# A recommendation tower on one core: the first turn's loads, copies and look-ups in another order

### Which function is being tuned?

```python
e = jnp.stack([tbl_f[ids[:, f]] for f in range(26)], axis=1)      # 2048 x 26 x 128
all_vecs = jnp.concatenate([dense[:, None, :], e], axis=1)         # 2048 x 27 x 128
inter = jnp.einsum('bnd,bmd->bnm', all_vecs, all_vecs)
rows, cols = np.triu_indices(27, k=1)
z = jnp.concatenate([dense, inter[:, rows, cols]], axis=1)
h = jnp.concatenate([z, dense], axis=1)                            # 2048 x 607
h = jnp.maximum(h @ W_top1 + b_top1, 0.0)                          # 512
h = jnp.maximum(h @ W_top2 + b_top2, 0.0)                          # 256
y = h @ W_top3                                                     # 2048 x 1
```

### What was edited?

The loads of tables 8 and 9 wait for the first tile's gram, and the ids of group (1, 1) are loaded ahead of them. The constants of `pairs_lo` and `pairs_hi` are copied by ScalarE from two smaller fills of VectorE. On TensorE the second tile's transposes go one or two at a time between the parts of the first gram, the two halves of look-up (1, 0) go around the first part of the second gram, and `tile_pairs(0, 0)` ahead of its last two parts. ScalarE raises tables 8 and 9 after `keep_pairs(0, 0)`. VectorE makes the selections (1, 1), lowers the pairs of tile 0 and picks the products of tile 1 ahead of `split_weights`.

```diff
--- before.py
+++ after.py
@@ -337,11 +337,14 @@
                 sp.dma_start(w1p[lo:hi, :, :], w1_source[lo:hi, :, :]).then_inc(weights_in, 16)
             sp.dma_start(w2s[:, :, :], w2.rearrange("(c k) n -> k c n", k=P)).then_inc(weights_in, 16)
             sp.dma_start(cols[:, :], columns[:, :]).then_inc(weights_in, 16)
+            ids_to_ring(1, 1)
+
+            sp.wait_ge(gram_made, 1)
             for m in range(8, NMT):
                 table_to_low(m)
             for turn in range(1, TURNS):
                 for g in looked_up_in(turn):
-                    if turn > 1 or g > 0:
+                    if turn > 1 or g > 1:
                         ids_to_ring(turn, g)
                     if g == 1:
                         dense_in_place(turn)
@@ -525,17 +528,21 @@
             look_ups(0)
             n = len(groups_in(0))
             gram(0, 0, 0)
+            transpose_group(0, n)
             gram(0, 0, 1)
-            transpose_group(0, n)
             transpose_group(0, n + 1)
             gram(0, 0, 2)
+            transpose_group(0, n + 2)
+            transpose_group(0, n + 3)
             gram(0, 0, 3)
-            for k in range(n + 2, 2 * n):
-                transpose_group(0, k)
-            look_up(1, 0)
-            for part in range(4):
-                gram(0, 1, part)
+            transpose_group(0, n + 4)
+            look_up_one(1, 0, 0)
+            gram(0, 1, 0)
+            look_up_one(1, 0, 1)
+            gram(0, 1, 1)
             tile_pairs(0, 0)
+            gram(0, 1, 2)
+            gram(0, 1, 3)
             pe.wait_ge(ones_ready, 2)
             for turn in range(1, TURNS - 1):
                 if turn == 1:
@@ -611,6 +618,13 @@
                         nc.scalar.copy(bank, table_hi[m][:, :, :].rearrange("p c d -> p (c d)")[:, part].bitcast(fp32)
                                        ).then_inc(high_copied, 1)
 
+            def ones_and_zeros():
+                act.wait_ge(constant_made, 2)
+                for n, pairs in enumerate((pairs_lo, pairs_hi)):
+                    constant = gram_b[0:K1, n * UB:(n + 1) * UB].rearrange("p (o b) -> p o b", o=1)
+                    nc.scalar.copy(pairs[:, :, :], constant.broadcast_to([K1, NC, UB])).then_inc(ones_ready, 1)
+                act.wait_ge(ones_ready, 2)
+
             def raise_weights():
                 act.wait_ge(weights_in, 6 * 16)
                 nc.scalar.copy(w1p_hi[:, :, :], w1p[:, :, :]).then_inc(weights_hi, 1)
@@ -702,6 +716,7 @@
             for k in range(2, len(groups_in(0))):
                 keep_group(0, k)
             keep_dense(0)
+            ones_and_zeros()
             n = len(groups_in(0))
             keep_group(0, n)
             keep_group(0, n + 1)
@@ -709,12 +724,11 @@
             for k in range(n + 2, 2 * n):
                 keep_group(0, k)
             raise_weights()
+            keep_dense(1)
+            keep_looked_up(1, 0)
+            keep_pairs(0, 0)
             raise_table(8)
             raise_table(9)
-            keep_dense(1)
-            keep_looked_up(1, 0)
-            act.wait_ge(ones_ready, 2)
-            keep_pairs(0, 0)
             for turn in range(1, TURNS - 1):
                 keep_look_ups(turn)
                 n = len(groups_in(turn))
@@ -756,12 +770,8 @@
                                       ).then_inc(row_no_ready, 1)
 
             def ones_and_zeros():
-                for n, pairs in enumerate((pairs_lo, pairs_hi)):
-                    nc.vector.memset(gram_b[0:K1, 0:NC * UB], float(n)).then_inc(constant_made, 1)
-                    dve.wait_ge(constant_made, n + 1)
-                    nc.vector.tensor_copy(pairs[:, :, :], gram_b[0:K1, 0:NC * UB].rearrange("p (c b) -> p c b", b=UB)
-                                          ).then_inc(ones_ready, 1)
-                    dve.wait_ge(ones_ready, n + 1)
+                for n in range(2):
+                    nc.vector.memset(gram_b[0:K1, n * UB:(n + 1) * UB], float(n)).then_inc(constant_made, 1)
 
             def split_table(m):
                 dve.wait_ge(hi_ready, m + 1)
@@ -851,13 +861,14 @@
                 split_table(2 * group + 1)
             ones_and_zeros()
             make_selection(1, 0)
+            dve.wait_ge(ones_ready, 2)
             pick_products(0, 0)
             lower_dense(0)
             sum_weights()
+            make_selection(1, 1)
+            lower_pairs(0, 0)
+            pick_products(0, 1)
             split_weights()
-            make_selection(1, 1)
-            pick_products(0, 1)
-            lower_pairs(0, 0)
             for turn in range(1, TURNS):
                 make_selection(turn, 2)
                 lower_pairs(turn, -1)
```

### What does the profiler show before the change?

How to read it: one execution, slowest core, us unless ns; L and a number is a source line. 1 busy time by engine, 2 the same in 40 slices (tenths; PEclk the granted TensorE clock), 3 DMA queues, 4 the chain that set the end, 5 groups by cost and what they waited for, 6 DMA issues and landing times.

```text
span 376.8 us, 13800 instructions
## 1 busy us (share of the span) xinstructions
PE 338.4 (90%) x6302; PEld 311.7 (83%) x6302; DVE 257.2 (68%) x258; ACT 120.3 (32%) x201; POOL 261.8 (69%) x280
## 2 busy tenths in 40 slices
PE   0665767999999998999999999999999998999896
PEld 0665657998889987899989989898989997898795
DVE  3998839997759937594659937792869925851431
ACT  3676336222223240234223240423132330422212
POOL 6777778777777777777777777777777777776000
PEclk9999969999999999999999999999999999999999
DMA  6999953431423325232533325232433223121000
GB/s 186 247 243 243 216 143 107 107 83 51 127 80 85 79 57 136 71 79 54 123 86 80 83 58 131 75 78 57 122 85 93 68 76 104 52 56 52 4 3 0
DMA packets 18080, 36.55 MB, mean 97 GB/s; under 512 B 5638, under 2 KB 7310, under 8 KB 18022
## 3 DMA queue, kind: packets, MB, share of 16 engines
q0 software_dynamic: 8704, 17.84, 19.1%
q1 hardware_dynamic: 9302, 17.82, 18.6%
q10 hardware_dynamic: 16, 0.01, 0.0%
HBM read 35.64 MB, written 0.01 MB: 95 GB/s over the span
## 4 chain that ended last, share of the span: by engine, by line
PE 83%; DMA 6%; ACT 4%; issue 4%; DVE 2%; SPq 1%; ACTq 0%; DVEq 0%
PE vec_ps L391 20%; PE vec_ps L393 18%; PE gram_ps L423 13%; PE h_ps L439 8%; PE vec_ps L408 7%; PE h_ps L440 6%; PE h_ps L441 6%; DMA table_raw<-tbl 6%; PE h_ps L502 2%; ACT vecs L636 2%; PE vec_ps L433 1%; PE h_ps L497 1%; ACT vecs L652 1%; ACT table_hi L603 1%; DVE select L788 1%
## 5 line engine op out<-in xcount | busy, mean ns | idle before, releaser
L366 POOL DMA_INDIRECT rows<-tbl,index x272 | 260.9, 959 | 84.0 <-issue 81.4
L788 DVE TENSOR_TENSOR select<-ids,row_ps 125x1024 fp32r<-125x1024 int32 (+1 forms) x144 | 178.6, 1299 | 3.7 <-DMA ids<-ids_matrix 3.7
L391 PE MATMUL vec_ps<-select,table_hi 125*128 125x256 f32 x624 | 158.1, 293 | 21.4 <-DVE table_lo L771 15.9
L393 PE MATMUL vec_ps<-select,table_lo 125*128 125x256 f32 x624 | 153.8, 284 | 1.2 <-issue 1.2
L391 PEld LDWEIGHTS vec_ps<-select,table_hi 125*128 125x128 f32 x624 | 119.5, 192 | 27.5 <-issue 20.8
L393 PEld LDWEIGHTS vec_ps<-select,table_lo 125*128 125x128 f32 x624 | 120.3, 193 | 1.4 <-issue 1.4
L423 PE MATMUL gram_ps<-vecs 128*27 128x27 f32 x4096 | 54.3, 194 | 10.8 <-issue 7.6
L423 PEld LDWEIGHTS gram_ps<-vecs 128*27 128x27 f32 x4096 | 44.7, 105 | 23.0 <-issue 12.4
L636 ACT COPY vecs<-vec_ps 128x512 f32<-128x512 f32 x36 | 29.2, 811 | 96.0 <-PE vec_ps L393 96.0
L839 DVE STREAM_TRANSPOSE gram_b<-gram_ps 128x864 f32<-128x864 f32 x16 | 17.3, 1081 | 45.8 <-PE gram_ps L423 45.8
L652 ACT COPY vecs<-vec_ps 128x512 f32<-128x512 f32 (+1 forms) x69 | 41.7, 657 | 12.3 <-PE vec_ps L408 12.3
(11 more groups left out here) (67 smaller groups left out, 280.3 us busy)
## 6 DMA issues: line engine op xcount, KB each, us to landing
ids<-ids_matrix SPq DMA_DIRECT2D x36, 240.0 KB
rows<-tbl,index POOLq DMA_INDIRECT x272, 2.6
table_raw<-tbl SPq DMA_DIRECT2D x6, 480.0 KB
table_raw<-tbl SPq DMA_DIRECT2D x4, 600.0 KB
dense_t<-dense_by_dim SPq DMA_DIRECT2D x8, 128.0 KB
w1p<-w_pairs SPq DMA_DIRECT2D x1, 672.0 KB
ids<-ids_matrix SPq DMA_DIRECT2D x36, 10.0 KB
w2s<-w SPq DMA_DIRECT2D x1, 512.0 KB
```

Source lines behind the costliest of these rows:

```text
L366: nc.gpsimd.indirect_dma_start(out=rows[r][:, v * D:(v + 1) * D], out_offset=None, in_=gather_tables[v][:, :], in_offset=bass.IndirectOffs ...
L391: nc.tensor.matmul(half, table_hi[m][:, c, :], chosen, start=c == 0 and i == 0, stop=False, skip_group_check=True)
L393: last = nc.tensor.matmul(half, table_lo[m][:, c, :], chosen, start=False, stop=c == STEPS[group] - 1, skip_group_check=True)
L788: nc.vector.tensor_tensor(select[:, k % SELECT_RING, 0:half, :], ids[slot][:, i:i + 1, :].broadcast_to([KV, half, UB]), numbers, ALU.is_eq ...
```

### What were the times without the change?

| | |
|---|---|
| Time, median of 3 runs | 378.13 us (377.44 to 381.71) |
| Profiled execution | 378.57 us, span 376.8 us |
| Busy, share of the span | TensorE 90%, VectorE 68%, ScalarE 32%, GpSimd 69% |
| Chain that ended last | TensorE 83%, DMA 6%, ScalarE 4% |
| TensorE from 44.0 to 47.8 us | busy 3.38 of 3.80 us, DMA share 0.99 |
| TensorE from 64.3 to 70.0 us | busy 4.54 of 5.70 us, one idle stretch of 1.16 us in look-up (1, 1) |
| VectorE from 65.0 to 80.0 us | busy 14.97 of 15.00 us |
| VectorE from 91.0 to 110.0 us | busy 10.31 of 19.00 us |

### What did the forecast say?

TensorE was taken to set the time; look-up (1, 1) going on 1.5 us later plus 2.7 us for the lowered clock made 4.2 us, so 378.1 + 4.2 = 382.3 us, range 377.8 to 386.5.

### What happened to the run time?

New time over old: 1.0211, so slower.

| | before | changed |
|---|---|---|
| Median | 377.79 us | 387.07 us |
| Profiled execution | 378.57 us | 389.42 us |
| Span | 376.8 us | 387.6 us |
| Mean granted clock over the profile | 0.986 | 0.969 |

The changed kernel is slower: ratio 1.0211, 95% interval 1.0168 to 1.0254. By the ratio the loss is 8.0 us, by the two medians 9.3 us. One execution of the second experiment (390.86 us) and one of the third (392.24 us) fell in a slower state and are left out of their medians and ratios.

The account below looks back on a forecast made before the run.

Parts of the forecast that it names:

- The chain behind the gram: From the second gram's end: 1.7 us to the high pairs, 0.55 lowering, 2.3 picking, 3.5 splitting; TensorE waits 8 us.
- The idle time that was to go: TensorE's idle 3.66 us at full DMA queues mostly goes, about 2 us idle stays; second gram ends at 59 us.
- The clock: Old fall behind the 3.66 us idle, 2.7 us, mostly goes; the 8 us wait lowers it again, another 2.7 us.
- No making up later: Behind look-up (1, 1) TensorE is nearly full, so the delay of 4.2 us stays to the end.

Follow-up runs that it names:

- the second experiment: Kernel before, with only VectorE's order changed: selection (1, 1), lowering tile 0's pairs, picking tile 1's products, then splitting the weights; 385.33 us, ratio 1.0147.
- the third: Changed kernel, with tables 8 and 9 loaded early again, without waiting for the first gram; 385.18 us, ratio 1.0163.

### Why the direction was right and the size too small

The prediction forecast a loss of 4.2 us, to 382.3 us; the loss was 9.3 us by the medians, to 387.07 us, and 8.0 us by the ratio of 1.0211 (1.0168 to 1.0254).

**The main cause.** TensorE waits for the low parts of the weights ahead of the second turn's look-ups. The change puts their making on VectorE behind the second tile's picking, which needs the second tile's gram from TensorE itself. So a chain runs while TensorE stands still: ScalarE's copies behind the gram, then lowering, picking and splitting on VectorE. It takes 8.55 us, from 65.41 to 73.96 us, where TensorE went on to the look-ups in about 0.3 us before. With that order of VectorE alone put into the old kernel it took 385.33 us, against 378.76 us, with a wait of 8.24 us. With the split alone put back in the changed kernel it took 379.91 us, which can't be told from the old time (ratio 0.9996 to 1.0067). The order alone is enough for a loss of 6.6 us of the 9.3, and without it the loss is gone.

**The chain behind the gram: right.** The prediction put the wait for it at 8 us; the trace has 8.55 us.

**The idle time that was to go: wrong, and this is the step that failed.** The prediction let the second gram end 5 us earlier, at 59 us instead of 64, since the tables would no longer fill the queues during the first gram, and left 2 us of idle time. Measured from the first gram's start, that is an end after 14.7 us; it came after 19.4 us (45.98 to 65.41), where it had been 19.8 us in the old kernel (44.26 to 64.02). These 4.7 us are about the whole of the miss: from the first gram's start to the end of look-up (1, 1) the changed kernel lost 8.8 us, against the 4.2 us forecast. The 3.66 us in the first gram did fall to 1.31 us, but the tables now load during the second gram, and there TensorE idled 4.27 us with a DMA share of 1.03: 5.58 us in all, not 2 us. The rest is smaller: `tile_pairs(0, 0)`, about 0.5 us, now stands inside this stretch, and some 0.6 us stay open. With the tables alone loaded early again the idle time went back, 4.24 us in the first gram and none in the second, and the time was 385.18 us. Idle time had moved with the load; the prediction had taken it away.

**The clock: the size about right, the cause off.** The prediction took the old fall of the clock away and charged 2.7 us for a second one in the 8 us wait. The old one did go: from 46.0 to 59.3 us the granted clock was 1.00. Look-up (1, 1) did run 4.83 us at the lower level (0.50, 1.2 GHz), about 2 us lost by the spacing of its matmuls and 2.4 us at most. But the clock had fallen before the wait, in the 4.27 us of idle time: the mean there is 0.80, and 0.50 in the whole wait. With the wait taken away by putting the split back, look-up (1, 1) still began at 0.50. In the old kernel with only VectorE's order changed, the clock stood at 1.00 ahead of the wait, at 0.65 on average in it and at 0.53 behind it, so there a wait of 8 us lowered it by itself. The Trainium skill's page "TensorE: Matmul & The Clock Gate", Part 1, lists two states of the clock, 1.2 and 2.4 GHz, and reports none between them from three measured kernels. The stretches here at 0.50 and 1.00 agree with that. The 0.80 is a mean over a change of level: 1.00 up to 61.5 us, 0.59 from there to 63.56 us, and 0.50 behind it.

**No making up later: right.** From the copy of look-up (1, 1) to the end the changed kernel took 307.3 us and the old one 307.0 us.

**The rest of the change.** With the split put back, all other parts of the change (smaller fills, ones copied by ScalarE, the order of transposes and look-ups, late tables) stand in the kernel together, and it takes 379.91 us: no gain and no loss that can be measured. It idles 0.94 + 3.43 + 1.25 = 5.62 us in this stretch, and the old kernel 3.66 + 0.79 + 1.16 = 5.61 us.

**Open.** With TensorE's wait moved behind the look-ups and VectorE's order left as changed, it took 381.58 us. In that run look-up (1, 1) idled 3.56 us ahead of its fourth matmul, against 1.25 us with the split put back, though the DMA share in it was 0.48 against 0.78. Whether VectorE's order has a part in that was not settled.

### What carries over to other kernels?

Before work is put later on one engine, look for the wait on another engine that counts it, and whether what now stands ahead of it needs that other engine: here one call moved down, the split of the weights, made TensorE wait for a chain that started with its own gram. An idle stretch that goes with full queues was moved here, and not saved, by delaying a load; look at what the engine will be doing when the load comes, and count the idle time there.

### What did the runs show of the hardware?

TensorE's idle stretches that no semaphore explains stand at the same places of its instructions, not at the same times. In all six kernels one comes between matmuls 52 and 53 of the 64 in the first gram's third part. Where tables 8 and 9 load late it took 0.94 to 1.31 us, in the changed kernel 1.31 us with a DMA share of 0.24 around it; where they load early it took 3.20 to 4.24 us, in the changed kernel with early tables 4.24 us with a share of 0.72. Another comes 253 matmuls later, within the second gram: 3.42 to 4.27 us where the tables load at that time, 0.79 and 1.15 us in the two kernels with the old order of TensorE; with the new order and the tables early it is absent. A third comes 127 matmuls behind that, ahead of the fourth matmul of look-up (1, 1), in the kernels where TensorE does not wait ahead of that look-up: 1.16 us in the old kernel, 1.25 us with the split put back, 3.56 us with TensorE's wait later. That fits the loading of TensorE's own instructions through the same DMA engines. The changed kernel's profile lists such a queue (packets, MB, share of 16 engines):

```profile
q8 instruction: 50, 0.82, 0.9%
```

That is 16.4 KB a packet. TensorE has 6302 matmuls and 6302 weight loads in that profile, which makes about 252 instructions a packet if the queue is its own; 127 matmuls with their loads are 254 instructions, and 253 are 506. The Trainium skill's page "Runtime: NRT & Kernel Launch", section "Instruction fetch mechanics", states that a sequencer fetches its instructions in 16 KiB blocks through a DMA queue of its own; the packet size agrees. The same section of the Trainium skill calls the cost of a block's end mostly hidden; here these stretches, if that is what they are, took up to 4.27 us while the queues were full. No run here took the instruction loading away, so the cause is argued and not shown.
